# A hybrid scan, attention and mixture-of-experts kernel: pooling four token blocks at a time, with a sixth slot of expert weights

## Time and profile before

| | us |
|---|---|
| time, median of 3 runs | 4711.0 (4705.61 to 4833.61) |
| profiled execution, its own time | 4718.6 |
| span of the slowest core (core 3) in the profile | 4716.9 |
| spans of the cores of the first half of the chip | 4701.4 to 4716.9, granted clock 0.919 to 0.923 |
| spans of the cores of the second half | 4679.5 to 4699.2, granted clock 0.933 to 0.936 |
| TensorE busy over the span | 3885.7 (82%) |
| VectorE / ScalarE busy over the span | 3631.7 (77%) / 3106.2 (66%) |
| first MoE of core 3: the pooling's TensorE work begins, expert products begin, outputs are turned | 4360.0, 4398.1, 4478.5 |
| second MoE of core 3: expert products begin | 4634.7 |

### The profile page before, as it was taken

The page is one execution under the profiler, slowest core; times in us unless marked ns, Lnnn a source line. Parts: engine busy times, 40 slices in busy tenths (PEclk is TensorE's granted clock), DMA queues, the critical chain, the costliest instruction groups (busy, mean ns, idle before and its releaser), DMA issues. The chain is left out here.

```text
span 4716.9 us, 114841 instructions; the slowest of 8 cores (4679.5 to 4716.9 us)
## 1 busy us (share of the span) xinstructions
PE 3885.7 (82%) x49466; PEld 1994.2 (42%) x49466; DVE 3631.7 (77%) x3743; ACT 3106.2 (66%) x4194; POOL 2761.5 (59%) x1278
## 2 busy tenths in 40 slices
PE   4899999888988668899998889887777777776767
PEld 1455455445544235444444544443333333332424
DVE  4798989999996658888889988876877777775141
ACT  4565666666665556666666666656999999996242
POOL 4798999999996369989899999970000000000000
PEclk7898989999999879999999999999999999998777
DMA  2232233233231055555554554430000000002614
GB/s 70 69 79 61 67 78 73 57 82 79 51 82 46 18 102 118 123 106 123 106 123 112 129 125 106 123 87 0 1 1 1 1 1 1 1 1 95 198 66 157
DMA packets 330563, 344.42 MB, mean 73 GB/s; under 512 B 184356, under 2 KB 195510, under 8 KB 329416
## 3 DMA queue, kind: packets, MB, share of 16 engines
q1 hardware_dynamic: 330056, 337.08, 29.0%
HBM read 285.11 MB, written 9.96 MB: 63 GB/s over the span
## 5 line engine op out<-in xcount | busy, mean ns | idle before, releaser
L679 POOL TENSOR_TENSOR arena<-xT,arena 128x1024 f32<-128x1024 f32 x1024 | 2394.6, 2378 | 140.9 <-DVE xT L619 139.2
L619 DVE TENSOR_TENSOR_SCAN xT<-arena,ps 128x512 f32<-128x512 f32 x1792 | 2133.9, 1258 | 215.6 <-ACT arena L544 140.6
L544 ACT ACTIVATE arena<-arena,na 128x512 f32<-128x512 f32 x2048 | 1360.7, 710 | 134.2 <-DVE xT L619 94.3
L388 PE MATMUL ps<-arena 64*64 64x128 f32 x32768 | 1130.4, 281 | 235.1 <-DVE xT L619 211.1
L388 PEld LDWEIGHTS ps<-arena 64*64 64x64 f32 x32768 | 921.2, 136 | 708.3 <-DVE xT L619 374.7
L422 PE MATMUL ps<-arena,pair 128*64 128x512 f32 x4096 | 1028.9, 624 | 67.3 <-POOL arena L679 66.9
L1346 POOL TENSOR_SCALAR_AFFINE_SELECT arena<-arena 128x128 f32<-128x128 f32 x32 | 20.6, 644 | 1114.2 <-ACT arena L1262 1114.2
L522 ACT ACTIVATE arena<-xT 128x2 f32<-128x2 f32 x896 | 180.5, 201 | 712.6 <-DVE xT L619 711.5
L1270 ACT ACTIVATE arena<-arena 128x6144 f32<-128x6144 f32 (+15 forms) x128 | 620.9, 4887 | 13.4 <-DVE arena L1296 13.3
L1296 DVE TENSOR_SCALAR arena<-VY,arena 128x2048 f32<-128x2048 f32 (+15 forms) x512 | 456.4, 946 | 124.6 <-PE ps L1233 119.1
L422 PEld LDWEIGHTS ps<-arena,pair 128*64 128x64 f32 x4096 | 254.2, 139 | 614.6 <-issue 455.3
(11 more groups left out here) (206 smaller groups left out, 3081.1 us busy)
## 6 DMA issues: line engine op xcount, KB each, us to landing
arena<-c_rows_dram SPq DMA_DIRECT2D x512, 256.0 KB, 4.3
arena<-b_diagonals_dram SPq DMA_DIRECT2D x160, 512.0 KB, 6.1
arena<-arena SPq DMA_DIRECT2D x160, 256.0 KB, 4.3
arena<-in_u_dram SPq DMA_DIRECT2D x39, 1024.0 KB, 14.8
VY<-in_u_dram SPq DMA_DIRECT2D x9, 1024.0 KB, 14.4
arena<-in_u_dram SPq DMA_DIRECT2D x13, 512.0 KB, 11.8
b_diagonals_dram<-arena SPq DMA_DIRECT2D x2, 2048.0 KB, 11.3
xT<-in_xT_dram SPq DMA_DIRECT2D x2, 1024.0 KB, 7.3
```

Of the source, the lines that this page charges most:

```text
L388: m = e.matmul(ps[HP * u:HP * u + HP, bank + r, P * tb:P * tb + P], duT[HP * r:HP * r + HP, st.it % 2, tb, HP * g:HP * g + HP], dg[HP * r: ...
L544: e.activation(a_ring[j // 2 % NAG][:, x], turned(d) if st.turn_b else d, ACT.Exp, scale=w["na"][:, st.kw, g, q:q + 1]).then_inc(a_ready, 1)
L619: e.tensor_tensor_scan(H[:, 2 * (i % NHS) + x, :], a_ring[i % NAG][:, x], turned(b) if st.turn_b else b, first, ALU.mult, ALU.add).then_in ...
L679: e.tensor_tensor(G[:, 2 * (i % NGS):2 * (i % NGS) + 2, :], H[:, 2 * (i % NHS):2 * (i % NHS) + 2, :], c, ALU.mult).then_inc(g_done, 1)
```

```diff
--- before.py
+++ after.py
@@ -243,8 +243,9 @@
                                                              sem("logits_exp"), sem("inverse_sum"), sem("routed"), sem("weights_scaled"))
         c_tok_ps, c_w_ps, c_tok, c_w, c_mm, c_out = (sem("block_tokens_psum"), sem("block_weights_psum"), sem("block_tokens"),
                                                      sem("block_weights"), sem("block_pooled"), sem("pooled_copied"))
-        d_w1 = [sem(f"w1_loaded{u}", False) for u in range(5)]
-        d_w2 = [sem(f"w2_loaded{u}", False) for u in range(5)]
+        c_fold = sem("pooled_halves_added")
+        d_w1 = [sem(f"w1_loaded{u}", False) for u in range(6)]
+        d_w2 = [sem(f"w2_loaded{u}", False) for u in range(6)]
         d_h, d_hb, d_hT, d_o = sem("hidden_in_psum"), sem("hidden_biased"), sem("hidden_ready"), sem("experts_used")
         d_in, d_raw, d_th, d_oc, d_to, d_ot = (sem("group_ready"), sem("hidden_copied"), sem("hidden_turned"), sem("output_copied"),
                                          sem("output_turned"), sem("output_kept"))
@@ -1361,10 +1362,12 @@
         hidT = [Cs[:, 2 + u, :].rearrange("p (e c m) -> p e c m", e=EG, c=4) for u in range(2)]
         out_rows = df[:, 2 * T + 2 * P:2 * T + 4 * P].rearrange("p (u o) -> p u o", u=2)
         eout = df[:, 2 * T:2 * T + 2 * P].rearrange("p (a o) -> p a o", a=2)
+        pooled_rows = df[:, 3 * T:3 * T + P]
         outT = df[:, 3 * T:3 * T + 4 * E64].rearrange("p (b e) -> p b e", b=4)
 
         slots = [(region("dg", 4 * T), region("dg", 4 * T, 4 * T)), (region("wide", 4 * T), region("wide", 4 * T, 4 * T)),
-                 (V[:, 1, 0:4 * T], V[:, 1, 4 * T:8 * T]), (whole("duT"), whole("a")), (region("H", 4 * T), whole("du"))]
+                 (V[:, 1, 0:4 * T], V[:, 1, 4 * T:8 * T]), (whole("duT"), whole("a")), (region("H", 4 * T), whole("du")),
+                 (Y[:, 1, 0:4 * T], Y[:, 1, 4 * T:8 * T])]
         NSLOT = len(slots)
         NGRP = E64 // EG
 
@@ -1420,31 +1423,34 @@
 
 
             def pool(s, e, f):
-                def turn(sb):
-                    i = f * 32 + sb
+                def turn(n):
+                    i = f * 8 + n
                     e.wait_ge(c_tok, val(i) - 2)
-                    for b in range(B):
-                        m = e.transpose(ps[:, 4 + sb % 2, b * P:b * P + P], img(b)[:, sb * P:sb * P + P], ident[:, :])
+                    for k in range(4):
+                        sb = 4 * n + k
+                        m = e.transpose(ps[:, 4 + n % 2, k * P:k * P + P], img(0)[:, sb * P:sb * P + P], ident[:, :])
                     m.then_inc(c_tok_ps, 1)
                     e.wait_ge(c_w, val(i) - 2)
-                    for p in range((B + 1) // 2):
-                        n = rows(p)
-                        m = e.transpose(ps[:, 6 + sb % 2, p * P:p * P + n], logit[0:n, p, sb * P:sb * P + P], ident[0:n, 0:n])
+                    for k in range(4):
+                        sb = 4 * n + k
+                        m = e.transpose(ps[:, 6 + n % 2, k * E64:k * E64 + E64], logit[0:E64, 0, sb * P:sb * P + P], ident[0:E64, 0:E64])
                     m.then_inc(c_w_ps, 1)
 
-                for sb in range(33):
-                    if sb < 32:
-                        turn(sb)
-                    if sb == 0:
+                for n in range(9):
+                    if n < 8:
+                        turn(n)
+                    if n == 0:
                         continue
-                    x = sb - 1
-                    e.wait_ge(c_tok, val(f * 32 + x))
-                    e.wait_ge(c_w, val(f * 32 + x))
-                    for b in range(B):
-                        a = b * E64
-                        m = e.matmul(ps[:, b, 0:E64], Cs[:, x % 2, b * P:b * P + P], Cs[:, 2 + x % 2, a:a + E64],
-                                     start=(x == 0), stop=(x == 31))
+                    x = n - 1
+                    e.wait_ge(c_tok, val(f * 8 + x))
+                    e.wait_ge(c_w, val(f * 8 + x))
+                    for k in range(4):
+                        u, sb = k % 2, 4 * x + k
+                        m = e.matmul(ps[E64 * u:E64 * u + E64, 0, 0:P], Cs[:, 2 + x % 2, k * E64:k * E64 + E64],
+                                     Cs[:, x % 2, k * P:k * P + P], start=(sb < 2), stop=(sb >= 30))
                     m.then_inc(c_mm, 1)
+                e.wait_ge(c_out, val(f, 3, 1))
+                e.matmul(ps[:, 1, 0:E64], pooled_rows, pair[:, :], start=True, stop=True).then_inc(c_fold, 1)
 
 
             def experts(s, e, f):
@@ -1537,11 +1543,11 @@
                                  accum_out=esum[0:n, p, 1:2]).then_inc(r_exp, 1)
 
             def pool(s, e, f):
-                for sb in range(32):
-                    e.wait_ge(c_w_ps, val(f * 32 + sb))
-                    if sb >= 2:
-                        e.wait_ge(c_mm, val(f * 32 + sb) - 2)
-                    e.activation(Cs[:, 2 + sb % 2, 0:E64 * B], ps[:, 6 + sb % 2, 0:E64 * B], ACT.Copy).then_inc(c_w, 1)
+                for n in range(8):
+                    e.wait_ge(c_w_ps, val(f * 8 + n))
+                    if n >= 2:
+                        e.wait_ge(c_mm, val(f * 8 + n) - 2)
+                    e.activation(Cs[:, 2 + n % 2, 0:4 * E64], ps[:, 6 + n % 2, 0:4 * E64], ACT.Copy).then_inc(c_w, 1)
 
             def experts(s, e, f):
                 settled(e)
@@ -1620,14 +1626,16 @@
 
             def pool(s, e, f):
                 e.memset(group_in[:, :, :, :], 0.0).then_inc(c_out, 1)
-                for sb in range(32):
-                    e.wait_ge(c_tok_ps, val(f * 32 + sb))
-                    if sb >= 2:
-                        e.wait_ge(c_mm, val(f * 32 + sb) - 2)
-                    e.tensor_copy(Cs[:, sb % 2, 0:P * B], ps[:, 4 + sb % 2, 0:P * B]).then_inc(c_tok, 1)
-                e.wait_ge(c_mm, val(f * 32 + 31))
-                e.wait_ge(c_out, val(f, 2, 0))
-                e.tensor_copy(pooled[:, 0:B, :], ps[:, 0:B, 0:E64]).then_inc(c_out, 1)
+                for n in range(8):
+                    e.wait_ge(c_tok_ps, val(f * 8 + n))
+                    if n >= 2:
+                        e.wait_ge(c_mm, val(f * 8 + n) - 2)
+                    e.tensor_copy(Cs[:, n % 2, :], ps[:, 4 + n % 2, :]).then_inc(c_tok, 1)
+                e.wait_ge(c_mm, val(f * 8 + 7))
+                e.wait_ge(c_out, val(f, 3, 0))
+                e.tensor_copy(pooled_rows, ps[:, 0, 0:P]).then_inc(c_out, 1)
+                e.wait_ge(c_fold, val(f))
+                e.tensor_copy(pooled[:, 0, :], ps[:, 1, 0:E64]).then_inc(c_out, 1)
                 e.memset(Cs[:, 2:4, :], 0.0)
 
             def experts(s, e, f):
@@ -1730,21 +1738,22 @@
                 n[0] += 1
 
             load_weights()
-            x.fetch(e, 0, range(NSLOT - 1))
+            x.fetch(e, 0, range(4))
             x.norm(e, 1)
             end()
-            x.fetch(e, 0, [NSLOT - 1])
+            x.fetch(e, 0, [4])
             for f in range(2):
                 x.logits(e, f)
                 end()
                 x.route(e, f)
                 end()
+                x.fetch(e, f, [5])
                 x.pool(e, f)
                 end()
                 x.experts(e, f)
                 end()
                 if f == 0:
-                    x.fetch(e, 1, range(NSLOT - 1))
+                    x.fetch(e, 1, range(4))
                 x.outputs(e, f)
                 end()
                 x.scatter(e, f, 0)
@@ -1756,7 +1765,7 @@
                     end()
                     x.norm(e, 3)
                     end()
-                    x.fetch(e, 1, [NSLOT - 1])
+                    x.fetch(e, 1, [4])
 
 
         NSTG = 7
```

## The result

The changed kernel took 4658.55 us (median of 4 runs, 4654.68 to 4663.24). The ratio to the kernel before is 0.9895, with a 95% interval of 0.9871 to 0.9919: 1.05% or about 50 us less (38 to 61 us of 4711). That is inside the 2% band and clear of noise. The ratio compares fast runs alone: all four of the changed kernel, and 4705.61 and 4711.0 us of the kernel before, whose other two runs (4809.06 and 4833.61) were in a slower state that some executions of every kernel here show. The profiled execution took 4660.33 us. Of its eight cores the slowest is core 7, with a span of 4658.6 us.

What follows compares the result with a forecast made beforehand. The prediction took TensorE to bound the poolings and DMA the experts stages: 21 us from both poolings plus clock gain made 31, experts 10, sum 41, so 4711 - 41 = 4670 us, range 4652 to 4690.

Steps and rivals of the forecast that it cites:

- Pooling bound by TensorE at the lower clock: Both MoE poolings: TensorE sets the pace at granted clock 0.50; 32 blocks take 36.3 us, 1.13 us each.
- Price of a group of four blocks, 2.9 us: Pooling: token turns 1.0, weight turns 0.9 and products 0.96 us make 2.9 us for four blocks, against 4.5.
- Filling the pipeline and the fold, 2.5 us: Each pooling: about 2.5 us on top of eight groups' 23 us, giving 26 us, a gain of 10.5 us.
- A higher clock inside the stage, 5 us on average: Each pooling: denser TensorE work may raise its clock, 5 us more gain; at full speed some 18 us a stage.
- Column halves: Pooling products: eight new instructions run two at a time, four times 0.24 us, so 0.96 us for four blocks.
- The strongest way to a slower kernel: Pooling: copies waited for, halves not overlapping, 4.5 us a group; fold adds 2.5 us, experts gain nothing: 4716 us.
- Experts bound by DMA: Experts stages: DMA is the limit; one group fewer to load saves 6.6 and 5.4 us, 12 us together.
- slot gates: Experts stages: gates of slot releases may eat a little of the 12 us, so 10 us is counted.

## Why the prediction had the mechanism and undersized the gain

The kernel became about 50 us faster, and the main cause is the pooling, turned and multiplied four blocks at a time: 34.4 us less in its two stages by the traces (38.1 to 21.0 us and 38.1 to 20.8). Behind it stands the sixth weight slot, 13.2 us less in the two experts stages. The prediction said 4670 us, 41 us less, with the time in 4652 to 4690 and a change within 2%; measured were 4658.55 us, 1.05% less, 38 to 61 us by the interval. The time lies in the range and the change in the 2% band, but the gain was put about 9 us too low: 31 us instead of 34.4 for the poolings, 10 instead of 13.2 for the experts. So the causes were right and the step that failed is the sizes in the sum, above all what a pooling saves at the lower clock: forecast 10.5 us a stage, measured 14.9 (38.1 to 23.2 us where the clock stayed low to the last group).

**Pooling bound by TensorE at the lower clock: right.** The 32 blocks took 1.13 us each at a granted clock of 0.50, with no waits between. The changed kernel takes 2.71 us for four blocks at the same clock. The stage went from 38.1 to 21.0 us in the first MoE and to 20.8 in the second.

**Price of a group of four blocks, 2.9 us: mis-sized by 0.19 us.** Token turns (1.0 forecast, 1.04 measured) and products (0.96 and 1.05) were near. The turns of the routing weights, whose blocks are 64x128 and not 128x128, were taken as 0.9 us for four and took 0.62. Net, the price was 1.5 us of a stage too high.

**Filling the pipeline and the fold, 2.5 us: too much.** A stage at the lower clock was forecast at 26 us from the first turn to the last copy; one with the low clock up to its last group took 21.6. Eight groups of 2.71 are 21.7 us, and behind the last product only the fold follows, 1.04 us from its first copy to the end of its last. The last group's turns and the last two groups' products ran at a higher granted clock (0.85), which by the price of the same rows at 0.50 saved an estimated 1.1 us. So the 4.4 us that the forecast missed are the price of the groups (1.5), the filling and the fold (some 1.4), this late rise (1.1) and rounding.

**A higher clock inside the stage, 5 us on average: right in kind, too large.** Where the clock stays low to the last group, the pooling lasts 23.2 us (up to the first expert product); the medians are 21.0 and 20.8, so an earlier rise gives 2.3 us a stage. The time of a stage at full speed, put at 18 us, was wrong too: with the clock up a group takes 1.56 us, 12.5 us for eight, and it is the late rise that keeps even the shortest stages at 17.5. That the forecast of the poolings came within 3.4 us is in part luck: per stage 4.4 us too little at the lower clock and 2.7 too much for the higher one.

**Column halves.** The forecast price rests on two halves at a time, and that is shown: with all blocks in one half the eight product instructions took 1.90 us instead of 1.05 at the lower clock. The strongest way to a slower kernel assumed that without the overlap a group takes 4.5 us and the gain is gone. That was wrong twice. At the lower clock such a group took 3.56 us, as the turns of the routing weights are shorter and TensorE did not wait for the copies. And the clock did not stay low, a reason the prediction did not have: with one half the stage still lasted 20.8 and 22.5 us (medians of the two MoEs), because the granted clock rose within 5.1 to 8.5 us on every core, while with two halves it rose after 6.3 to 15.2 us (10 of 16 stages) or only in the last group (6 of 16). At the lower clock the one-half product is even slower than the old one, tokens stationary, in groups of four (1.90 against 1.76 us), and yet its stage is 6 to 8 us shorter than that one's 29.0 us: this difference is all clock. Why the clock rises with the one order and not with the other no run here shows.

**What the gain is made of.** Groups of four with the old product took the pooling from 38.1 to 29.0 us; weights stationary and two column halves on top took it to 21 (5.8 us of this at the lower clock, the rest by the clock's rise). The order of operands alone, one block at a time, made it 45.0 us. So the two edits are not two independent gains: the second is a loss of 6.9 us without the first, and a gain of 8 us with it. The Trainium skill, page "TensorEngine Tiling (Array Packing)", section "When to Use Tiling", names this very swap of stationary and streaming operand, with 2x column tiling, for a moving dimension of 64; the traces agree where instructions of both halves stand next to each other in groups of four blocks (eight in 1.05 us, against 1.76 in the old order), and not one block at a time (0.62 us for two, against 0.48). The same page, section "Key Properties", says that a change of the tiling mode drains TensorE. The traces fit that: in a run of four, token turns start 0.21 to 0.27 us apart, but a turn takes 0.35 to 0.41 us up to the next row when a turn of the 64-row weights follows it. No run changes the number of mode changes with all else kept, so this part is argued and not shown.

**Experts bound by DMA: right, and mis-sized by 3.2 us.** One group fewer to load was priced at 6.6 and 5.4 us, then cut from 12 to 10 for slot gates. The stages got shorter by 7.2 and 6.0 us, and no such cut shows. Taking the slot away again made them 82.6 and 65.9 us, and with the slot but a pooling of 45.0 us they were 76.0 and 60.5 us. So it is the slot and not the pooling that shortens them. The four kernels with six slots had 76.0 to 78.8 and 59.6 to 61.5 us, the two with five 82.6 to 83.9 and 65.7 to 65.9, so the slot is worth 3.8 to 7.9 us in the first MoE and 4.2 to 6.3 in the second, and no finer size is sure. Its load is hidden in the pooling, where DMA was idle: it is over some 8 us after the first turn.

**What stays open.** The changed stages give 47.6 us, the whole part from the first load of weights for the closing stages (MoE and linear attention) 42.2, the times 50. The stages between, which did not change, vary by some us between executions (the linear attention with its norm had 43.0 to 50.4 us in these kernels), and the interval of 38 to 61 us covers all three.

## What to carry to other kernels

Where TensorE hops between small products of different shapes, first batch each kind: the turns of four blocks cost 1.61 us where they had cost 2.6, and here a swap of operands with column halves paid only then. Price a stage at both granted clocks and ask in which one the new order will run; a busy share of 100% does not tell. A resident slot that is filled while DMA is idle takes its load off a stage bound by DMA, here 6 to 7 us for 2 MiB and 6 us for 1.5 MiB.

## What the runs showed of the hardware

The granted clock does not follow TensorE's busy time in the profile. With the tokens stationary, TensorE is shown busy for 5.00 of 5 us in window after window, and the clock stays at 0.50 for the whole stage of 29.0 us, on all cores. With the weights stationary and 128 columns moved one instruction after another in one half, turns first run at the higher clock (four in less than 0.9 us) 5.1 to 8.5 us after the first turn, in all 16 stages. With two halves side by side it rises later, after 6.3 to 15.2 us in 10 of 16 stages. The Trainium skill, page "TensorE: Matmul & The Clock Gate", section "What's actually happening", puts it as "the default state is throttled, and activity releases the throttle"; the one-half kernel agrees (0.50, 0.71, 1.00, 1.00 in its first four windows of 5 us), while the tokens-stationary kernel, drawn as busy throughout, kept 0.50.

A product with weights of 64 columns whose two instructions stand alone between turns holds up TensorE for 0.62 us, 0.14 more than one with 128 weight columns and 64 moving (0.48 us), at the same lower clock. Side by side in groups of four blocks the order turns round: eight such instructions take 1.05 us in two halves, against 1.76.
